# Layer 0 of a two-layer decoder: split projections, context mixing on VectorE, weight halves made in the context stage, comparisons in four instructions, early row fetch

## What was changed

- Attention: each f32 matmul of the q, k and v projections becomes three f32r matmuls, of high and low halves. The weight halves are made once at the start (three instructions each on ScalarE and VectorE). The halves of the rows are made for each batch: a copy on ScalarE in slot 6, a subtraction on VectorE in slot 7, and copies for v at slot 0 on ScalarE and GpSimd. GpSimd also adds the kept normalised rows to x.
- Context: the projections of the context rows are all made before the first unit, the scores have two buffers, and the two mixing operations of GpSimd become one on VectorE. The expert weights are halved here, in 16 pieces, two in each step from the third on.
- Routing: TensorE adds x to the shared expert's output through a product with the identity, and ScalarE writes it to x. The units are spread otherwise over VectorE's steps, with 7 of 8 ahead of the table's matmuls in place of 5. The 96 comparisons on VectorE and 32 on GpSimd become four on VectorE, with 64 scalings on ScalarE. The pair weights are computed after the table, and GpSimd fetches the first four blocks of rows as soon as the table is read.

```diff
-                pe.wait_ge(q_scaled, 1)
-                pe.wait_ge(loaded["wk"], 16)
-                pe.wait_ge(loaded["wv"], 16)
+                pe.wait_ge(w_split, 3)
                 pe.wait_ge(loaded["wo"], 16)
                 project(0, 0)
 
             def project(b, p):
 
                 if p == 0:
-                    ln_in.wait_kept(pe, b + 1)
+                    pe.wait_ge(next_split, b + 1)
                 pe.wait_ge(a_kept, b * PAIRS + p)
-                for k, w in enumerate((g.wq, g.wk)):
-                    mm = pe.matmul(psA[:, k, :], w[:, p * P:(p + 1) * P], g.xnT[:, bass.ds(b * S, S)], start=True, stop=True)
+                at = slice(p * P, (p + 1) * P)
+                for k in range(2):
+                    pe.matmul(psA[:, k, :], w_hi[:, k, at], next_hi[:], start=True, stop=False)
+                    pe.matmul(psA[:, k, :], w_lo[:, k, at], next_hi[:], start=False, stop=False)
+                    mm = pe.matmul(psA[:, k, :], w_hi[:, k, at], next_lo[:], start=False, stop=True)
                 mm.then_inc(a_done, 1)
...
-                               start=True, stop=True)
+                    pe.wait_ge(cur_hi_ready, b + 1)
+                    pe.wait_ge(cur_lo_ready, b + 1)
+                rows, at = slice((p % 2) * P, (p % 2 + 1) * P), slice((p // 2) * S, (p // 2 + 1) * S)
+                pe.matmul(psM[:, 0:S], cur_hi[:, rows], w_hi[:, 2, at], start=True, stop=False)
+                pe.matmul(psM[:, 0:S], cur_hi[:, rows], w_lo[:, 2, at], start=False, stop=False)
+                mm = pe.matmul(psM[:, 0:S], cur_lo[:, rows], w_hi[:, 2, at], start=False, stop=True)
...
-                        act.wait_ge(ln_in.kept, START + b + 1)
+                        act.wait_ge(next_rounded, b + 1)
                         act.sem_inc(act_seen, 1)
-                        nc.scalar.copy(cur[:], g.xnT[:, bass.ds(b * S, S)]).then_inc(cur_ready, 1)
+                        nc.scalar.copy(cur_hi[:], next_hi[:].bitcast(F32)).then_inc(cur_hi_ready, 1)
...
                     if prep and p == 6:
                         ln_in.keep(act, b + 1, psM[:, 0:S], act_seen)
                     if has_unit(p, 2):
...
+            def round_next(b):
+                act.wait_ge(ln_in.kept, START + b + 1)
+                act.sem_inc(act_seen, 1)
+                nc.scalar.copy(next_hi[:], g.xnT[:, bass.ds(b * S, S)]).then_inc(next_rounded, 1)
+
             def first():
                 ln_in.keep(act, 0, psM[:, 0:S])
+                round_next(0)
+                for k, name in enumerate(("wq", "wk", "wv")):
+                    act.wait_ge(loaded[name], 16)
+                    nc.scalar.activation(w_hi[:, k, :], w_in[k][:], ACT.Copy, scale=1.0 if k else -(DH0 ** -0.5)).then_inc(w_rounded, 1)
...
+            def split_next(b):
+                if not (isinstance(b, int) and b == 0):
+                    dve.wait_ge(cur_lo_ready, b)
+                dve.wait_ge(next_rounded, b + 1)
+                dve.sem_inc(seen, 1)
+                nc.vector.tensor_tensor(next_lo[:], g.xnT[:, bass.ds(b * S, S)], next_hi[:].bitcast(F32), ALU.subtract).then_inc(next_split, 1)
...
+                split_next(0)
+                for k in range(3):
+                    dve.wait_ge(w_rounded, k + 1)
+                    nc.vector.scalar_tensor_tensor(out=w_lo[:, k, :], in0=w_in[k][:], scalar=1.0 if k else -(DH0 ** -0.5),
+                                                   in1=w_hi[:, k, :].bitcast(F32), op0=ALU.mult, op1=ALU.subtract).then_inc(w_split, 1)
...
+                        nc.gpsimd.tensor_copy(cur_lo[:], next_lo[:].bitcast(F32)).then_inc(cur_lo_ready, 1)
...
+            def add_rows(b):
+                at = bass.ds(b * BT, BT)
+                pool.wait_ge(ln.rows_kept, b * BT + BT)
+                pool.sem_inc(pool_seen, 1)
+                nc.gpsimd.tensor_tensor(g.x[:, at, :], g.x[:, at, :], g.rows[:, at, :], ALU.add)
...
             def scores(u):
-                if u:
-                    pe.wait_ge(leaky_done, u)
+                if u >= 2:
+                    pe.wait_ge(leaky_done, u - 1)
                 for j in range(2):
-                    mm = pe.matmul(psX[j * L:(j + 1) * L, 0:S], g.ctxT[:, (2 * u + j) * L:(2 * u + j + 1) * L],
+                    mm = pe.matmul(psX[j * L:(j + 1) * L, u % 2, 0:S], g.ctxT[:, (2 * u + j) * L:(2 * u + j + 1) * L],
                                    g.xnT[:, (2 * u + j) * S:(2 * u + j + 1) * S], start=True, stop=True)
                 mm.then_inc(x_scores, 1)
 
-            def project(u):
-                if u:
-                    pe.wait_ge(cw_kept, u)
-                pe.matmul(psW[:, 0:2 * D], g.ctxT[:, 2 * u * L:2 * (u + 1) * L], g.wcat[:, 1, :], start=True, stop=True).then_inc(cw_done, 1)
-
-            def mix(u):
+            def project():
+                for h, ps in enumerate((psE, psQ)):
+                    for k in range(UB):
+                        u = UB * h + k
+                        pe.matmul(ps[:, k, :], g.ctxT[:, 2 * u * L:2 * (u + 1) * L], g.wcat[:, 1, :], start=True, stop=True).then_inc(cw_done, 1)
+
+            def query_part(u):
                 for k in range(UB):
+                    if u == 0 and k % 2 == 0:
+                        pe.wait_ge(cw_kept, 3 + k // 2)
                     if u and k % 2 == 0:
                         pe.wait_ge(q_kept, 2 * (u - 1) + k // 2 + 1)
                     at = slice(u * UQ + k * P, u * UQ + (k + 1) * P)
                     pe.matmul(psQ[:, k, :], g.xnT[:, at], g.wcat[:, 0, :], start=True, stop=True).then_inc(q_done, 1)
+            def context_part(u):
                 pe.wait_ge(e_done, 2 * u + 2)
                 if u:
                     pe.wait_ge(invz_done, u)
                 for k in range(UB):
                     mm = pe.matmul(psL[:, NT * E + k:NT * E + k + 1], e_bd[:, u % 2, k * P:(k + 1) * P], ones[:], start=True, stop=True)
                 mm.then_inc(z_done, 1)
-                pe.wait_ge(cw_kept, u + 1)
+                pe.wait_ge(cw_kept, 4)
                 for k in range(UB):
                     if u and k % 2 == 0:
                         pe.wait_ge(pre_done, UB * (u - 1) + k + 2)
-                    pe.matmul(psE[:, k, :], e_bd[:, u % 2, k * P:(k + 1) * P], cw[:, u % 2, :], start=True, stop=True).then_inc(c_done, 1)
+                    pe.matmul(psE[:, k, :], e_bd[:, u % 2, k * P:(k + 1) * P], cw[:, u, :], start=True, stop=True).then_inc(c_done, 1)
 
             def turn(u):
                 pe.wait_ge(rows_done, UB * (u + 1))
@@ -681,24 +740,27 @@
                     mm = pe.transpose(psN[:, k * P:(k + 1) * P], g.rows[:, UB * u + k, :], g.ident[:])
                 mm.then_inc(turned, 1)
 
-            def logits(u, s):
+            def logits(u):
                 pe.wait_ge(kept, u + 1)
-                pe.wait_ge(invz_done, min(s, UNITS))
+                pe.wait_ge(invz_done, min(u + 3, UNITS))
                 for k in range(UB):
                     t = UB * u + k
                     mm = pe.matmul(psL[:, t * E:(t + 1) * E], g.xnT[:, t * P:(t + 1) * P], g.router[:], start=True, stop=True)
                 mm.then_inc(logits_done, 1)
 
-            for s in range(UNITS + 3):
+            for s in range(UNITS + 4):
                 if s < UNITS:
                     scores(s)
-                    project(s)
-                if s >= 3:
+                if s == 0:
+                    project()
+                if 1 <= s <= UNITS:
+                    query_part(s - 1)
+                if s >= 4:
+                    logits(s - 4)
+                if 1 <= s <= UNITS:
+                    context_part(s - 1)
+                if 3 <= s < UNITS + 3:
                     turn(s - 3)
-                if 1 <= s <= UNITS:
...
+            def round_weights(i):
+                act.wait_ge(weights_in[i // 4], 16)
+                nc.scalar.copy(g.in_hi[:, i, :], g.in_lo[:, i, :].bitcast(F32)).then_inc(hi_done, 1)
+
             for s in range(UNITS + 3):
                 if s < UNITS:
                     tenths(s)
                     squares(s)
+                if 1 <= s <= UNITS:
+                    keep_q(s - 1)
+                if s < UNITS:
+                    exps(s)
+                for i in SPLIT.get(s, ()):
+                    round_weights(i)
+                if 1 <= s <= UNITS:
+                    tanhs(s - 1)
                 if s >= 3:
                     keep(s - 3)
-                if s < UNITS:
-                    exps(s)
-                if 1 <= s <= UNITS:
-                    keep_q(s - 1)
...
-            def apart(u):
-                pool.wait_ge(hid_done, u + 1)
-                if u:
-                    pool.wait_ge(part_done, u)
-                nc.gpsimd.tensor_tensor(diff[:], g.rows[:, rows(u), :], hid[:], ALU.subtract).then_inc(diff_done, 1)
-                if u:
-                    pool.wait_ge(x_done, u)
-                nc.gpsimd.tensor_tensor(x_hid[:], g.x[:, rows(u), :], hid[:], ALU.add).then_inc(x_hid_done, 1)
 
...
```

(251 more changed lines are left out.)

90 lines of the change are left out of this document (39 added, 51 removed).

## The computation

```python
def attention(x, Wq, Wk, Wv, Wo, bo):            # 16 heads of 64, causal, linear bias
    q, k, v = x @ Wq, x @ Wk, x @ Wv             # then split into heads
    scores = q @ k.T * scale + bias              # softmax, @ v, @ Wo + bo

def context(query, context):                     # 64 context rows per sequence
    attn = leaky_relu(context @ query.T, 0.1)
    a = softmax(l2norm(attn).T * 9)
    cat = concatenate([query, a @ context])
    h, g = tanh(cat @ W_lin), sigmoid(cat @ W_gate)
    return query * g + h * (1.0 - g)

def experts(xn):                                 # probs, top 2 of 8, weights to sum 1
    out = sum(comb[:, e:e+1] * swiglu(xn, gate_up[e], down[e]) for e in range(8))
    return out + swiglu(xn, shared_gate_up, shared_down)
```

## Baseline

| what | us |
|---|---|
| median of three runs | 1744.41 (1743.11 to 1745.42) |
| the profiled execution: time, span | 1735.23, 1733.4 |

### Its profile

The page is one execution under the profiler, slowest core; times in us unless marked ns, Lnnn a source line. Parts: engine busy times, 40 slices in busy tenths (PEclk is TensorE's granted clock), DMA queues, the critical chain, the costliest instruction groups (busy, mean ns, idle before and its releaser), DMA issues. The chain is left out here.

```text
span 1733.4 us, 38581 instructions
## 1 busy us (share of the span) xinstructions
PE 1519.8 (88%) x11126; PEld 1090.1 (63%) x11127; DVE 1165.6 (67%) x3687; ACT 992.3 (57%) x2564; POOL 493.9 (28%) x736
## 2 busy tenths in 40 slices
PE   7999999999999776459999948999999868887798
PEld 4777777777776564238888835555555535555497
DVE  5776777677767375755666637777777728994465
ACT  5776777677767344106666626666666625553254
POOL 3222222222222243443333222222222012221033
PEclk9999999999999876669999969999999979997899
DMA  6000000000000300001111110000000000000000
GB/s 198 2 0 0 0 0 0 0 0 0 0 0 1 146 25 25 1 5 42 42 46 42 37 49 12 12 12 12 12 12 12 1 1 1 0 0 1 1 25 25
DMA packets 34214, 34.67 MB, mean 20 GB/s; under 512 B 5744, under 2 KB 29936, under 8 KB 33392
## 3 DMA queue, kind: packets, MB, share of 16 engines
q1 hardware_dynamic: 29808, 25.08, 4.5%
q0 software_dynamic: 4352, 8.92, 2.1%
HBM read 25.07 MB, written 8.91 MB: 20 GB/s over the span
## 5 line engine op out<-in xcount | busy, mean ns | idle before, releaser
L556 POOL TENSOR_SCALAR a_prob<-a_prob,a_inv 128x128 f32<-128x128 f32 (+1 forms) x256 | 127.0, 507 | 387.6 <-DVE a_inv L468 387.6
L414 ACT ACTIVATE a_prob<-a_psS,a_low 128x128 f32<-128x128 f32 (+1 forms) x512 | 210.5, 438 | 0.6 <-DVE a_low L458 0.6
L458 DVE CUSTOM_DVE_ANT_0 a_psS<-a_psS,a_bias 128x128 f32<-128x128 f32 (+1 forms) x512 | 167.6, 389 | 56.2 <-PE a_psS L295 39.4
L1590 ACT ACTIVATE a_probT<-a_psZ 128x512 f32<-128x512 f32 x256 | 138.9, 594 | 75.6 <-PE a_psZ L1402 75.6
L405 ACT COPY a_probT<-a_psT 128x384 f32<-128x384 f32 x256 | 123.5, 482 | 96.2 <-PE a_psT L336 94.1
L1663 DVE TENSOR_REDUCE a_low<-a_psS 128x4 f32<-128x1024 f32 x128 | 156.2, 1221 | 26.9 <-PE a_psS L1402 24.6
L336 PE MATMUL a_psT<-ident,a_prob 128*128 128x128 f32 x768 | 133.2, 282 | 2.8 <-ACT a_probT L405 2.7
L336 PEld LDWEIGHTS a_psT<-ident,a_prob 128*128 128x128 f32 x768 | 88.0, 140 | 60.2 <-issue 48.6
L295 PE MATMUL a_psS<-a_qk 64*128 64x128 f32 (+1 forms) x1024 | 120.0, 353 | 1.3 <-ACT a_qk L397 0.9
L1196 POOL DMA_INDIRECT e_rows<-rows_dram,source x72 | 68.2, 948 | 160.8 <-PE e_psX L1230 136.9
L414 ACT ACTIVATION_READ_ACCUMULATOR a_prob<-a_psS,a_low 128x1 f32 x512 | 113.8, 222 | 0.0
(11 more groups left out here) (301 smaller groups left out, 3928.8 us busy)
## 6 DMA issues: line engine op xcount, KB each, us to landing
sorted_out<-e_y SPq DMA_DIRECT2D x72, 64.0 KB, 1.5
in_lo<-in_gate_up SPq DMA_DIRECT2D x4, 1024.0 KB, 9.3
x<-in_x SPq DMA_DIRECT2D x8, 256.0 KB, 6.8
down<-in_down SPq DMA_DIRECT2D x1, 2048.0 KB, 16.7
rows_dram<-rows SPq DMA_DIRECT2D x8, 256.0 KB, 2.3
out<-x SPq DMA_DIRECT2D x8, 256.0 KB, 2.3
e_rows<-rows_dram,source POOLq DMA_INDIRECT x72, 2.7
a_sel_in<-in_sel SPq DMA_DIRECT2D x1, 1024.0 KB, 4.8
```

The lines of the kernel that those rows point to most:

```text
L414: nc.scalar.activation(prob[:, 2 * (p % 4) + k, lo:hi], psS[:, u, lo:hi], ACT.Exp, bias=low[:, u, i:i + 1], scale=-1.0, accum_out=total[:, ...
L458: nc.vector.tensor_tensor_reduce(psS[:, u, lo:hi], psS[:, u, lo:hi], bias0[:, 2 * p + k, lo:hi], 1.0, LEAST, ALU.add, ALU.min, low[:, u, i ...
L556: nc.gpsimd.tensor_scalar(w, w, inv[:, 2 * (q % 2) + 1, i:i + 1], 1.0, ALU.mult, ALU.mult).then_inc(norm_done[1], 1)
L1590: nc.scalar.activation(probT[:, (p + half + 1) % 2, 2 * half + c, :, :].rearrange("p j s -> p (j s)"), psZ[:, c, :], ACT.Exp, scale=-1.0). ...
```

## Timing with the edit

The kernel now needs 2.6% less time.

| what | before | after |
|---|---|---|
| median, us | 1744.91 (1743.11 to 1749.69, 4 runs) | 1697.61 (1696.88 to 1698.51, 4 runs) |
| the profiled execution: time, span | 1735.23, 1733.4 | 1697.44, 1695.0 |

The ratio is 0.9737, with a 95% interval of 0.972 to 0.9753: 47.3 us by the medians. The two spans differ by 38.4 us only: the profiled execution of the kernel before, at 1735.23 us, was shorter than any of its four timed ones. The kernel before was therefore profiled a second time.

What follows compares the result with a forecast made beforehand. No single engine was taken to bound the touched stages, except TensorE, nearly always busy in attention. Routing -33, context -6 and attention -3 summed to -42 us, so 1702 us, 1684 to 1720 in 8 of 10 cases.

Steps and rivals of the forecast that it cites:

- The largest term: Routing stage: choice of experts -19, comparisons -4 and the way after the table -10, in sum -33 us.
- The term for the choice of experts: Routing stage: with the weight halving gone and units spread better, 45 us become about 26, -19 us.
- The term for the comparisons: Routing, comparisons to table read: four wide comparisons still feed 64 scalings on ScalarE; 24.7 us become 21, -4 us.
- The term for the way behind the table: Routing after the table read: one unit and rows already there take 11 us, for 18.1 and 3 more: -10 us.
- The term for context: Context stage: mixing leaves GpSimd, VectorE takes one operation, halving lands here; period 9.2 to 8.5 us, -6 us.
- The term for attention: Attention: only v's projection shortens the slot; extra ScalarE and VectorE work and the weight split take part back; -3 us.
- The step that failed: Attention: q and k savings bring little, since transposes start 1.26 us apart behind ScalarE's copy, with or without a projection between.
- The wait that the forecast named: Attention: the second group of transposes waits behind ScalarE's copy, starting 1.26 us after the first.
- The estimate for v: Attention: v's projection shortens the slot by 0.09 us, 11 us in 128 slots.
- the later start: Start of the kernel, counted under attention: splitting the weights there costs 2 us.
- The way in which it could have ended slower: Attention: three short matmuls with own weight loads cost 0.4 us more per slot, 51 us, ending at 1753 us; slower: 0.03.

## Afterwards

### Why the forecast of 1702 us held, and which term of it was wrong

The kernel went from 1744.91 to 1697.61 us. The forecast was 1702 us, from a sum of -33 us for the routing stage, -6 for context and -3 for attention. Against the second trace of the kernel before, whose time of 1743.2 us is near the median, the three gave 36.6, 2.5 and 8.4 us. The largest term was right in its parts, and in its mechanism as far as that was tested. That the sum came within 5 us is in part luck: attention gave 5.4 us more than forecast, and context 3.5 less.

**The main cause is the routing stage, and in it the place of the weight halving.** The stage went from 91.2 to 54.5 us, up to the first expert columns. With the halving alone put back at its head, the way to the comparisons took 40.6 us in place of 23.2: 17.4 of the 36.7 us. GpSimd subtracted there in pieces of 4.6 us, and three VectorE operations of 0.3 to 0.43 us took 4.1 to 4.6 us beside them, some 12 of the 17.4 us, while ScalarE's 7.3 us of copies kept silu of the first unit back. That agrees with the Trainium skill, "SBUF — State Buffer", section "SBUF: two separate sides": VectorE and GpSimd share a port pair as an exclusive lock, held for a whole instruction, and an operation of VectorE with two operands in SBUF, or one in a mode that uses two ports, can be the one that waits. Two of the three slow operations (4.06 and 4.60 us) read two tensors in SBUF; the third (4.49 us) reads one, and no trace shows its mode. An operation with an operand in PSUM took its usual 0.69 us there. The granted clock of TensorE was 0.65 with the halving at the head and 0.84 without; what that alone costs was not separated.

**The term for the choice of experts** was forecast from 45 to 26 us and came out at 23.2. The 4.5 us that the halving does not explain (45.1 to 40.6) are left for the new spread of the units and for x added by TensorE; neither was undone, so that is argued and not shown.

**The term for the comparisons** was forecast at 21 us up to the table read, and is 20.8, from 24.7. With one comparison for each column again it took 24.3 us, and the kernel 2.0 us more, which is within the spread of its executions. Four wide instructions save little, since 64 scalings on ScalarE, busy for 16.0 us, end last in place of GpSimd's 32 comparisons, 19.7 us long.

**The term for the way behind the table** was forecast from 21 to 11 us, and went from 21.4 to 10.5. With the first fetch behind the barrier again it took 14.5 us, so 4.0 us are the fetch; the kernel took 1.4 us more. The other 6.9 us go with two units that now run ahead of the table; that they alone make it was not tried.

**The term for context** was forecast at 6 us and measured as 7.4 against one trace of the kernel before and 2.5 against another (100.3 and 95.4 to 92.9 us); the two traces are of one program, and what makes them differ by 4.9 us is open. The forecast took the period of a unit from 9.2 to 8.5 us. From tanh to tanh it was 10.2 us on average in one trace of the kernel before and 9.6 in the other, and is 8.4 now. Of what seven periods gain, 13.1 or 8.3 us, the longer way to the first tanh takes back 1.7 and the way behind the last one 4.0 or 4.1. The term hides two large parts. With the halving out of the stage it takes 84.9 us, so the halving costs it 8.0 us, of which 3.8 stand at one place: the last normalisation of VectorE takes 4.94 us beside GpSimd in place of 1.12. With the mixing back on GpSimd, which has the halving as well by then, it takes 104.2 us, and the kernel 9.6 us more. In sum the halving was worth moving: 17.4 us won in one stage, 8.0 paid in the other, and 10.6 us on the whole kernel.

**The term for attention was wrong: -3 us forecast, -9.0 measured** against the first trace, and -8.4 against the second. The step that failed is the one that took the gap of 1.26 us between two groups of transposes as set by ScalarE's copy, so that the q and k projections would save little; the sum put them at nothing. The figure came from slots of the last batch. In the loop the gap was 1.24 us and TensorE's own work set it: the weight load of the second group began 0.05 us behind the copy's end, and its first matmul came 0.13 us later, behind the k projection. The split projections let the gap fall to 1.12 us, and only there does the copy stop it. With q and k alone put back to f32 matmuls the slot was 3.68 us, against 3.76 before and 3.61 after, and the kernel 8.3 us slower, of which 1.0 us is a scaling at the start that came back with them. So both projections pay, q and k 0.07 us and v, by what is left, 0.08 us a slot. The wait that the forecast named is there, but takes only a part: six short matmuls at 0.12 us each are, by estimate, 0.15 us shorter than the 0.87 us of the four passes that they replace, and 0.07 of it reached the slot. The estimate for v (0.09 us) and for the later start (2 us; 1.7 or 1.3 measured) were near, and the slots with the added work on ScalarE grew from 4.43 to 4.59 us.

**The way in which it could have ended slower** was three short matmuls with a weight load each, at 0.4 us a slot more. It did not happen: a short matmul of 256 columns follows the one before it by 0.12 us, six of them take 0.8 us with the first one's start, and the four passes of two f32 matmuls took 0.87.

**What was undone and what was not.** Put back one at a time, the halving, the mixing, the q and k projections, the comparisons and the fetch cost 10.6, 9.6, 8.3, 2.0 and 1.4 us, 31.9 of the 47.3 us. The spread of the units, x added by TensorE, the projections of the context rows made ahead, the two buffers of the scores and the v projection were not undone.

### What to carry to other kernels

Before GpSimd gets a block of work beside VectorE, look at the mean of VectorE's small operations in that stretch: where operations of 0.4 us take 4, the block's length is what they wait for, and in smaller pieces at another place it cost 8.0 us where it had cost 17.4. Whether a wait or the engine's own queue sets a gap is to be read in the steady loop, not in the last batch: compare the end of the copy, the weight load and the first matmul behind it. And before two traces are subtracted, compare the stages whose code did not change, and a second trace of one of the kernels: here the context stage alone took 100.3 and 95.4 us in two traces of one program.

### What the runs showed of the hardware

In layer 1's attention, a loop with the same code in all kernels, one trace of the kernel before took 354.5 us between the first and the last row minimum, and seven other traces took 368.9 to 371.3: the second one of the kernel before, that of the changed kernel and those of its variants. The difference comes 13 times, once in each pass of the loop. There ScalarE starts a copy 1.03 us after the matmul that released it, and two of its next instructions are late as well, where in the short trace the copy starts at once; VectorE then idles 2.6 us. It does not go with the program, since one program gave both. What makes ScalarE late at that instruction in one execution and not in another stays open.

An f32 matmul of the projections shows in the traces as two passes and an f32r one as one. A short f32r matmul of 256 columns follows another by 0.12 us, against 0.216 us for one of the two passes of an f32 matmul of the same width, both at a granted clock of 1.00 (2.4 GHz). The first short one behind an f32 transpose starts 0.03 us after the transpose, where an f32 matmul starts 0.11 us after it, and is followed only after 0.20 us; the two together are as long as 0.11 and 0.12 us, so nothing is lost at the change between the two kinds. Three short ones thus take, by estimate, 0.36 us where the two passes take 0.43, and the 0.08 us a slot that v gave is near that.
